# The last stage of a weighted-sum and matrix kernel: four adds on another engine, other pieces of the weights and of the loads

## The chip, the cores and the metric

One Trainium2 chip, 1 core. The metric is the time of one execution on the device in microseconds, the median of several runs.

## The reference

```python
h = sigmoid(einsum('bts,st->bs', x, W1) + b1)   # x: 1024 x 24 x 1024, W1: 1024 x 24
y = h @ W2.T + b2                               # W2: 1024 x 1024, y: 1024 x 1024
```

All of it is float32; x alone is 100.7 MB, W2 4.2 MB and y 4.2 MB.

## The kernel before

The work is cut into four stages, 0 to 3 (STAGES, line 25). A stage takes 512 rows of b (four tiles of 128) and 512 columns of s (four columns of 128): stages 0 and 1 the first 512 rows, stages 2 and 3 the others. Stages 0 and 2 hold the first half of s; their products with W2 and b2 are kept in y ("keep"). Stages 1 and 3 hold the second half; theirs are added to y and stored ("last").

In a stage, h before the sigmoid is a sum over 24 t, made on two ways. The last of the t (17 or 18) come as ring loads: SP loads x for one t into one of five ring slots (line 333); PE turns each 128 x 128 tile into PSUM (line 368), and DVE multiplies by the column of W1 and adds to acc (line 504). A unit is that work for one load and one column: four tiles, or two where the load is of two row tiles only. The first 6 or 7 t are parts (54 in all, numbered 0 to 53 over the stages): SP loads 128 x 2 x 512 elements, 512 KB, into one of seven nat slots (line 327), POOL multiplies by W1 (line 672) and adds up (line 680), and PE turns the sum in natural units ("n"), which DVE adds to acc (line 502). In stage 3 parts 40 to 46 are for the first two row tiles (f0), 47 to 53 for the others (f1).

In stages 2 and 3 some t, the fourth number of a line of STAGES, are loaded in two parts of 512 KB, all the first halves (row tiles 0 and 1) ahead of all the second halves. So the first half of the rows is done, goes through the sigmoid on ACT (lines 620 and 625) and can enter its products while the second half is loading. h is held as a high part, rounded by ACT, and a low part, which DVE subtracts from it (line 519); W2 likewise. A product, one of 8 per stage (a row tile and 512 columns of the output), is 12 matmul steps of high x high, low x high and high x low (line 467), and one more for b2 where it is kept. SPREAD (line 32) says how many of these steps are put between which units: (stage, first unit, end, steps). So PE's order is written out by hand: a unit, then the steps due after it. The four products of the first half of stage 3 run between its last units; DVE adds them to y (line 538). The last four products, 48 steps, run after all units (line 420), in banks of their own; NARROW = 24 says that the last 24 units use only three of the five banks of the units, so that two are free for these.

The order of the loads is SP's program: for each ring load, first the parts that are placed there (the lists of places in STAGES), each with a wait until its nat slot is free, then the ring load, with a wait until PE has turned the load that used its slot. W2 comes in two pieces into y as a buffer (lines 336 and 339), behind the ring loads W2_LOADS of stage 0; PE turns it in 16 pieces of four tiles behind the units W2S (line 397), ACT keeps the high parts (line 582) and DVE makes the low ones (line 511). Half of the pieces has 512 of the 1024 columns of W2 for all its rows, so each row piece is 2 KB. PE fills a wait by idle transposes where FILL says so (line 356): 8 ahead of unit 348, which is unit 72 of stage 3, the first of its second half. At the end SP stores each finished product of stage 3 (line 343). The first two row tiles' stores, and those of stages 0 and 1, go by ACT's queue (line 612).

## Time and profile before

| | |
|---|---|
| median of 3 runs | 306.35 us (306.14 to 306.36) |
| the profiled execution | 305.98 us |
| its span, first to last instruction | 304.2 us |
| busy share: PE, DVE, POOL, ACT | 84%, 81%, 79%, 19% |
| mean granted clock of TensorE | 0.961 |
| HBM read and written | 104.97 MB and 4.19 MB |

Busy time is one number for the whole span; which engine or queue ends a stretch is seen in the slices, the chain of waits and the timeline. Times within the span count from its first instruction. The profiled execution is one run, with 1.8 us around its span.

### The profile page before, as it was taken

What the parts mean: (1) busy time and instruction counts of PE and PEld (TensorE: products, weight loads), DVE (VectorE), ACT (ScalarE), POOL (GpSimd) and SP (SyncE); (2) the same over time, 40 slices, a digit from 0 to 9 for tenths busy, and PEclk for the clock granted to TensorE, in tenths of its full rate; (3) what the DMA queues carried; (4) which work ended last, traced back from release to release, by engine and by line L of the source; (5) the groups of instructions that cost most, each with busy time, mean ns of one, the idle gap of its engine ahead of it and who ended that gap; (6) DMA issues with size and microseconds to landing.
All of it is one profiled execution on the core that took longest, in us unless ns stands there. A gap on an engine that the chain in (4) does not pass through costs nothing.

```text
span 304.2 us, 4878 instructions
## 1 busy us (share of the span) xinstructions
PE 256.7 (84%) x1697; PEld 217.3 (71%) x1697; DVE 246.7 (81%) x464; ACT 57.1 (19%) x99; POOL 240.0 (79%) x109
## 2 busy tenths in 40 slices
PE   0809687898198999999789779998999989899995
PEld 0709577787094878888678658886888868788684
DVE  0306979899588968878999969999998989899953
ACT  4103213422016100010060000040151010500130
POOL 2599999305799999999993999999993997989500
PEclk9978979999789999999799979999999999999999
DMA  7999999999999999999999999999999999999103
GB/s 229 392 387 386 386 387 386 386 387 387 387 387 386 385 387 385 387 386 386 386 386 386 387 396 387 397 381 388 387 386 403 388 387 386 386 387 363 63 34 138
DMA packets 56411, 109.47 MB, mean 360 GB/s; under 512 B 3642, under 2 KB 3650, under 8 KB 56388
## 3 DMA queue, kind: packets, MB, share of 16 engines
q1 hardware_dynamic: 55792, 107.06, 95.8%
q10 hardware_dynamic: 596, 2.11, 1.7%
q8 instruction: 13, 0.21, 0.3%
q14 instruction: 10, 0.08, 0.1%
HBM read 104.97 MB, written 4.19 MB: 359 GB/s over the span
## 4 chain that ended last, share of the span: by engine, by line
PE 39%; POOL 23%; DMA 19%; issue 11%; DVE 3%; ACT 2%; SPq 1%; POOLq 1%; DVEq 0%; ACTq 0%
PE xbank L368 20%; PE pbank L467 14%; POOL nat L680 12%; POOL nat L672 11%; DMA ring<-in_r_x 11%; DMA nat<-in_r_x 8%; PE pbank L420 2%; PE xbank L420 2%; DVE acc L504 2%; ACT hbank L625 1%; POOLq L167 1%; PE pbank L457 1%; DVE h_lo L519 1%; ACT h_hi L620 1%; SPq L327 1%
## 5 line engine op out<-in xcount | busy, mean ns | idle before, releaser
L504 DVE SCALAR_TENSOR_TENSOR acc<-xbank,w,acc 128x256 f32<-128x256 f32 (+1 forms) x360 | 197.3, 597 | 29.6 <-PE xbank L368 25.5
L368 PE MATMUL xbank<-ident,ring 128*128 128x128 f32 x1104 | 175.8, 282 | 32.4 <-DMA ring<-in_r_x 27.2
L368 PEld LDWEIGHTS xbank<-ident,ring 128*128 128x128 f32 x1104 | 139.7, 145 | 63.2 <-DVE acc L504 17.4
L672 POOL TENSOR_TENSOR nat<-nat,w1all 128x1024 f32<-128x1024 f32 x54 | 128.1, 2378 | 36.3 <-DMA nat<-in_r_x 32.9
L680 POOL TENSOR_TENSOR nat<-nat 128x1024 f32<-128x1024 f32 x46 | 109.4, 2378 | 3.6
L467 PE MATMUL pbank<-w_hi,h_hi 128*128 128x512 f32 x112 | 52.1, 465 | 1.1 <-DVE y L538 0.9
L467 PE MATMUL pbank<-w_lo,h_hi 128*128 128x512 f32 x112 | 50.4, 450 | 0.0
L467 PE MATMUL pbank<-w_hi,h_lo 128*128 128x512 f32 x112 | 45.9, 455 | 0.0
L620 ACT ACTIVATE h_hi<-acc,b1col 128x256 fp32r<-128x256 f32 (+1 forms) x24 | 13.7, 572 | 81.5 <-DVE acc L504 81.4
L607 ACT COPY y<-pbank 128x512 f32<-128x512 f32 x16 | 9.4, 586 | 80.4 <-PE pbank L467 80.3
L467 PEld LDWEIGHTS pbank<-w_hi,h_hi 128*128 128x128 f32 x112 | 21.5, 192 | 2.5 <-ACT h_hi L620 1.3
L498 DVE TENSOR_SCALAR acc<-xbank,w 128x512 f32<-128x512 f32 x16 | 11.8, 744 | 12.6 <-PE xbank L368 12.6
L467 PEld LDWEIGHTS pbank<-w_lo,h_hi 128*128 128x128 f32 x112 | 21.6, 193 | 0.4
L467 PEld LDWEIGHTS pbank<-w_hi,h_lo 128*128 128x128 f32 x112 | 19.1, 190 | 0.0
L368 PE MATMUL xbank<-ident,nat 128*128 128x128 f32 x64 | 11.8, 299 | 6.5 <-POOL nat L680 6.5
L502 DVE TENSOR_TENSOR acc<-xbank,acc 128x256 f32<-128x256 f32 x32 | 12.3, 418 | 4.1 <-PE xbank L368 4.0
L519 DVE TENSOR_TENSOR h_lo<-hbank,h_hi 128x256 fp32r<-128x256 f32 (+1 forms) x24 | 12.2, 508 | 3.7 <-ACT hbank L625 3.1
L368 PEld LDWEIGHTS xbank<-ident,nat 128*128 128x128 f32 x64 | 9.0, 156 | 8.4 <-issue 6.3
L582 ACT CAST w_hi<-pbank 128x512 fp32r<-128x512 f32 x16 | 9.4, 586 | 27.8 <-PE pbank L397 27.8
L625 ACT ACTIVATE hbank<-acc,b1col 128x256 f32<-128x256 f32 (+1 forms) x24 | 13.1, 545 | 5.7 <-DVE h_lo L519 4.7
L397 PE MATMUL pbank<-ident,y 128*128 128x128 f32 x64 | 10.2, 283 | 2.5 <-DVE w_lo L511 2.1
L577 ACT COPY w1all<-pbank 128x512 f32<-128x512 f32 x14 | 8.2, 585 | 18.8 <-PE pbank L386 18.8
(37 smaller groups left out, 94.5 us busy)
## 6 DMA issues: line engine op xcount, KB each, us to landing
ring<-in_r_x SPq DMA_DIRECT2D x44, 1024.0 KB, 12.9
nat<-in_r_x SPq DMA_DIRECT2D x54, 512.0 KB, 11.9
ring<-in_r_x SPq DMA_DIRECT2D x50, 512.0 KB, 11.7
y<-in_L_rec_W SPq DMA_DIRECT2D x2, 2048.0 KB, 11.5
out_y<-y ACTq DMA_DIRECT2D x4, 512.0 KB, 6.3
out_y<-y SPq DMA_DIRECT2D x8, 256.0 KB, 2.1
w<-in_L_rec_W SPq DMA_DIRECT2D x1, 96.0 KB, 2.5
nat<-in_L_rec_b ACTq DMA_DIRECT2D x3, 4.0 KB
```

Source lines behind the costliest of these rows:

```text
L368: mm = pe.transpose(xbank[xbank_of(u)][:, a * P:(a + 1) * P], tile, ident[:, :])
L397: mm = pe.transpose(pbank[m % 2][:, j * P:(j + 1) * P], w2_half[:, oh * JT + j, c % NC * P:(c % NC + 1) * P], ident[:, :])
L420: mm = pe.matmul(tail_bank(n)[:, :], a[:, c, j * P:(j + 1) * P], w[:, STAGES[LAST][1] + c, cols], start=c == 0 and k == 0, stop=last and k ...
L467: mm = pe.matmul(pbank[n % 2][:, :], a[:, c, rows], w[:, STAGES[i][1] + c, cols], start=r == 0, stop=r == per - 1)
L498: nc.vector.tensor_scalar(total, bank, weight, None, ALU.mult).then_inc(unit_added, 1)
L502: nc.vector.tensor_tensor(total, bank, total, ALU.add).then_inc(unit_added, 1)
L504: nc.vector.scalar_tensor_tensor(out=total, in0=bank, scalar=weight, in1=total, op0=ALU.mult, op1=ALU.add).then_inc(unit_added, 1)
L519: nc.vector.tensor_tensor(h_lo[:, c, rows], h_held(i, p), h_hi[:, c, rows].bitcast(F32), ALU.subtract).then_inc(h_lo_ready, 1)
L620: nc.scalar.activation(h_hi[:, c, rows], acc[:, c, rows], ACT.Sigmoid, bias=bias).then_inc(h_hi_ready, 1)
L625: nc.scalar.activation(h_held(i, p), acc[:, c, rows], ACT.Sigmoid, bias=bias).then_inc(h_ready, 1)
L672: nc.gpsimd.tensor_tensor(slot, slot, row, ALU.mult).then_inc(nat_weighed, 1)
L680: nc.gpsimd.tensor_tensor(slot, slot, nat[:, (m - 1) % NATS, :, :], ALU.add).then_inc(nat_added, 1)
```

## The change

Five things are changed together. The four products of the first half of stage 3 are no longer added to y by DVE: ACT copies each from PSUM into a nat slot that is free by then, and POOL, after its last part, adds it to y; SP waits for POOL's count for these four stores. W2 is loaded by halves of its rows, each row whole (4 KB), behind ring loads 4 and 11 instead of 0 and 9, and its pieces are turned four units later. Stage 2 loads 8 t in two parts instead of 11, stage 3 15 instead of 14. All lists of places, the units at which natural sums are turned, SPREAD, FILL and NARROW (41) are new. The low parts of stage 3's first half go by the common rule, five units and more after their sums, instead of right behind them.

```diff
 STAGES = (
-    (0, 0, 6, 0, (6, 16), (0,), (0, 1, 1, 1, 1, 3, 5, 5, 5, 6, 15, 17, 17, 17), "keep"),
-    (0, 4, 7, 0, (6, 16), (1,), (1, 1, 2, 2, 2, 4, 4, 5, 8, 10, 10, 10, 11, 13, 15), "last"),
-    (4, 0, 7, 11, (16, 27), (2, 0), (0, 5, 5, 5, 6, 6, 11, 16, 17, 21, 21, 21, 21, 26, 26), "keep"),
-    (4, 4, 7, 14, (13, 30), (0, 2), (5, 6, 9, 11, 15, 17, 17, 23, 23, 27), "last"),
+    (0, 0, 6, 0, (9, 11), (0,), (1, 1, 2, 2, 2, 4, 6, 8, 8, 8, 9, 11, 12, 12, 12, 17), "keep"),
+    (0, 4, 7, 0, (6, 16), (1,), (1, 1, 2, 3, 3, 8, 9, 11, 12, 13, 13, 15, 15), "last"),
+    (4, 0, 7, 8, (7, 23), (2, 1), (2, 4, 4, 5, 6, 7, 10, 10, 14, 15, 18, 20, 22, 23, 24), "keep"),
+    (4, 4, 7, 15, (13, 30), (0, 2), (4, 4, 9, 13, 13, 17, 19, 22, 23, 27), "last"),
 )
...
 SPREAD = (
-    (1, 3, 53, 104),
-    (2, 0, 102, 92),
-    (2, 29, 90, 13),
-    (2, 80, 118, 21),
-    (3, 1, 24, 37),
-    (3, 26, 77, 38),
-    (3, 77, 116, 36),
-    (3, 84, 114, 1),
-    (3, 92, 131, 10),
+    (1, 3, 73, 104),
+    (2, 0, 105, 105),
+    (2, 25, 100, 16),
+    (2, 74, 93, 4),
+    (3, 2, 21, 29),
+    (3, 22, 70, 41),
+    (3, 73, 103, 29),
+    (3, 89, 122, 2),
+    (3, 104, 131, 22),
 )
...
-FILL = {348: 8}
+FILL = {25: 8, 57: 4, 98: 8, 112: 2, 411: 14}
...
     TAIL = NC
-    NARROW = 24
+    NARROW = 41
     FREE = XBANKS - 2
...
-    W2_LOADS = (0, 9)
-    w2_v = W2.rearrange("(j p) s -> p j s", p=P)
+    W2_LOADS = (4, 11)
+    w2_v = W2.rearrange("(h j p) s -> h p j s", p=P, j=JT)
...
         y_added = sem("y_added")
+        part_moved = sem("part_moved")
+        pool_added = sem("pool_added")
         group_stored = [sem(f"group_stored{n}") for n in range(2)]
...
-        w2_half = y[:, :, :].rearrange("p j (a n) -> p (j a) n", n=BANK)
-        def w2_piece(m):
-            n, r = divmod(m, OH * NC)
-            return n, n * NC + r % NC, r // NC
+        MOVED = OH * CUT
+        MOVES = len(parts) - pools[LAST]
+        def moved_to(n):
+            return nat[:, (MOVES + n // HALF) % NATS, n % HALF, :]
...
         SETS = {q: q for q in range(EARLY)}
-        SETS.update({32 + q: EARLY + q for q in range(SETN - EARLY)})
+        SETS.update({37 + q: EARLY + q for q in range(SETN - EARLY)})
...
-        W2S = {7 + 3 * m if m < SC else 41 + 3 * (m - SC): m for m in range(OH * SC)}
+        W2S = {11 + 3 * m if m < SC else 45 + 3 * (m - SC): m for m in range(OH * SC)}
...
                     if i == 0 and at == W2_LOADS[0]:
-                        sp.dma_start(w2_half, w2_v[:, :, :BANK]).then_inc(w2_loaded[0], 16)
+                        sp.dma_start(y[:, :, :], w2_v[0]).then_inc(w2_loaded[0], 16)
                     if i == 0 and at == W2_LOADS[1]:
                         sp.wait_ge(w2_turned, SC)
-                        sp.dma_start(w2_half, w2_v[:, :, BANK:]).then_inc(w2_loaded[1], 16)
+                        sp.dma_start(y[:, :, :], w2_v[1]).then_inc(w2_loaded[1], 16)
             for n in range(OUTS):
                 j, cols = out_half(n)
-                sp.wait_ge(y_added, added_at[LAST] + n + 1)
+                if n < MOVED:
+                    sp.wait_ge(pool_added, n + 1)
+                else:
+                    sp.wait_ge(y_added, added_at[LAST] + n - MOVED + 1)
                 sp.dma_start(out_v[:, JT + j, cols], y[:, j, cols]).then_inc(stored, 16)
...
             def turn_w2(m):
-                n, c, oh = w2_piece(m)
-                if m % SC == 0:
+                n, c = divmod(m, SC)
+                if c == 0:
                     pe.wait_ge(w2_loaded[n], 16)
...
                 for j in range(JT):
-                    mm = pe.transpose(pbank[m % 2][:, j * P:(j + 1) * P],
-                                      w2_half[:, oh * JT + j, c % NC * P:(c % NC + 1) * P], ident[:, :])
+                    mm = pe.transpose(pbank[m % 2][:, j * P:(j + 1) * P], y[:, j, c * P:(c + 1) * P], ident[:, :])
                 mm.then_inc(w2_turned, 1)
...
-                    pe.wait_ge(y_added, added_at[LAST] + OH * CUT + n - 3)
+                    pe.wait_ge(part_moved, MOVED + n - 3)
                 if k == 0 and n == 0:
...
                         pe.wait_ge(part_kept, kept_at[back] + at + 1)
-                    if back >= 0 and fate[back] != "keep":
+                    if back == LAST:
+                        pe.wait_ge(part_moved, at + 1)
+                    elif back >= 0 and fate[back] != "keep":
                         pe.wait_ge(y_added, added_at[back] + at + 1)
...
             def split_w2(m):
-                _, c, oh = w2_piece(m)
-                cols = slice(oh * BANK, (oh + 1) * BANK)
+                n, c = divmod(m, SC)
+                cols = slice(n * BANK, (n + 1) * BANK)
                 dve.wait_ge(w_hi_ready, m + 1)
...
                     u = min(UNITS, max(u + 1 + narrow, sum_end(i, p) + 3 + 2 * narrow))
-                    if i == LAST and p < NC:
-                        u = part_end(LAST) + max(0, p - NC + 2)
                     lows.setdefault(u, []).append((i, p))
...
                     for g in range(outs_due(u - 2), outs_due(u - 1)):
-                        if fate[g // OUTS] != "keep":
+                        if g // OUTS != LAST and fate[g // OUTS] != "keep":
                             add_out(g // OUTS, g % OUTS, pbank[g % 2])
...
-            rest = range(outs_due(UNITS - 2), OUTS * LAST + OH * CUT)
-            if NARROW:
-                for g in rest:
-                    add_out(LAST, g - OUTS * LAST, pbank[g % 2])
             for piece in lows.get(UNITS, ()):
                 low_part(*piece)
-            if NARROW == 0:
-                for g in rest:
-                    add_out(LAST, g - OUTS * LAST, pbank[g % 2])
             for n in range(OH * CUT, OUTS):
...
             def high_w2(m):
-                _, c, oh = w2_piece(m)
+                n, c = divmod(m, SC)
                 act.wait_ge(w2_turned, m + 1)
-                nc.scalar.copy(w_hi[:, c, oh * BANK:(oh + 1) * BANK], pbank[m % 2][:, :]).then_inc(w_hi_ready, 1)
+                nc.scalar.copy(w_hi[:, c, n * BANK:(n + 1) * BANK], pbank[m % 2][:, :]).then_inc(w_hi_ready, 1)
...
+            def move_out(n):
+                if n % HALF == 0:
+                    act.wait_ge(nat_added, sums_made(MOVES + n // HALF + 1))
+                act.wait_ge(out_summed, OUTS * LAST + n + 1)
+                nc.scalar.copy(moved_to(n), pbank[n % 2][:, :]).then_inc(part_moved, 1)
...
                                 keep_out(g // OUTS, g % OUTS)
+                            elif g // OUTS == LAST:
+                                move_out(g % OUTS)
                         kept = outs
...
                         sigmoid(i, p)
+            for g in range(kept, OUTS * LAST + MOVED):
+                move_out(g - OUTS * LAST)
...
                     add_sum(m)
+            for n in range(MOVED):
+                j, cols = out_half(n)
+                pool.wait_ge(part_moved, n + 1)
+                pool.wait_ge(part_kept, kept_at[LAST - 1] + n + 1)
+                nc.gpsimd.tensor_tensor(y[:, j, cols], moved_to(n), y[:, j, cols], ALU.add).then_inc(pool_added, 1)
```

## Rows read from the trace of the kernel before

**Rows 1.** The page's slices, 40 of the span: PE's granted clock, GB/s

```profile
PEclk9978979999789999999799979999999999999999
...
GB/s 229 392 387 386 386 387 386 386 387 387 387 387 386 385 387 385 387 386 386 386 386 386 387 396 387 397 381 388 387 386 403 388 387 386 386 387 363 63 34 138
```

**Rows 2.** Table by windows, us: busy (x) of each engine, then clock, DMA, GB/s

```profile
278.00:286.00 8.00, 7.59 (x50) 5.95 (x49) 7.54 (x19) 0.00 (x0) 7.38 (x4) 1.00 0.54 199
```

**Rows 3.** End of the chain of waits: start us, us, what, count

```profile
299.60 1.37 PE pbank L420 x6
300.99 0.69 DVE y L538
```

**Rows 4.** Timeline of PE: start us, us, instructions [idle before <-releaser]

```profile
260.96 1.04 PE L356 MATMUL xbank<-ident 128*128 128x128 f32 x8
262.97 0.44 PE L368 MATMUL xbank<-ident,ring 128*128 128x128 f32 x2 [0.98 <-DMA ring<-in_r_x]
...
289.79 0.70 PE L420 MATMUL xbank<-w_hi,h_hi 128*128 128x512 f32 x2
```

**Rows 5.** Timeline of POOL, last stage

```profile
260.29 2.38 POOL L672 TENSOR_TENSOR nat<-nat,w1all 128x1024 f32<-128x1024 f32 x1 [0.18 <-DMA nat<-in_r_x]
...
271.07 2.39 POOL L672 TENSOR_TENSOR nat<-nat,w1all 128x1024 f32<-128x1024 f32 x1 [1.13 <-DMA nat<-in_r_x]
...
283.17 2.37 POOL L680 TENSOR_TENSOR nat<-nat 128x1024 f32<-128x1024 f32 x1
```

**Rows 6.** Groups by line and shape, 262 to 292 us: busy, mean ns

```profile
L368 PE MATMUL xbank<-ident,ring 128*128 128x128 f32 x112 | 20.4, 276 | 1.1 <-DMA ring<-in_r_x 1.0
```

**Rows 7.** Timeline of DVE, second half of the last stage

```profile
263.70 0.47 DVE L504 SCALAR_TENSOR_TENSOR acc<-xbank,w,acc 128x256 f32<-128x256 f32 x1
264.33 0.42 DVE L519 TENSOR_TENSOR h_lo<-hbank,h_hi 128x256 fp32r<-128x256 f32 x1 [0.15 <-ACT hbank L625]
264.68 9.44 DVE L504 SCALAR_TENSOR_TENSOR acc<-xbank,w,acc 128x256 f32<-128x256 f32 x23
274.04 0.68 DVE L538 TENSOR_TENSOR y<-pbank,y 128x512 f32<-128x512 f32 x1
274.63 1.26 DVE L504 SCALAR_TENSOR_TENSOR acc<-xbank,w,acc 128x256 f32<-128x256 f32 x3
...
281.22 4.52 DVE L504 SCALAR_TENSOR_TENSOR acc<-xbank,w,acc 128x256 f32<-128x256 f32 x11
286.13 0.76 DVE L502 TENSOR_TENSOR acc<-xbank,acc 128x256 f32<-128x256 f32 x2 [0.39 <-PE xbank L368]
286.81 1.65 DVE L504 SCALAR_TENSOR_TENSOR acc<-xbank,w,acc 128x256 f32<-128x256 f32 x4
...
289.05 0.48 DVE L504 SCALAR_TENSOR_TENSOR acc<-xbank,w,acc 128x256 f32<-128x256 f32 x1
```

**Rows 8.** Groups of DVE by line and shape, 0 to 90 us

```profile
L504 DVE SCALAR_TENSOR_TENSOR acc<-xbank,w,acc 128x512 f32<-128x512 f32 x66 | 46.4, 746 | 13.4 <-PE xbank L368 12.1
L511 DVE TENSOR_TENSOR w_lo<-pbank,w_hi 128x512 fp32r<-128x512 f32 x16 | 10.9, 682 | 0.0
```

**Rows 9.** Timeline of ACT, last stage

```profile
264.35 0.59 ACT L607 COPY y<-pbank 128x512 f32<-128x512 f32 x1
288.16 0.51 ACT L620 ACTIVATE h_hi<-acc,b1col 128x256 fp32r<-128x256 f32 x1 [23.22 <-DVE acc L504]
```

**Rows 10.** DMA queues on the page: packets, MB, share of 16 engines

```profile
q1 hardware_dynamic: 55792, 107.06, 95.8%
q10 hardware_dynamic: 596, 2.11, 1.7%
```

**Rows 11.** Table by windows around stage 2's start, PE first

```profile
176.00:178.00 2.00, 0.45 (x2) 0.02 (x1) 0.77 (x2) 0.00 (x0) 2.00 (x2) 1.00 1.04 410
178.00:180.00 2.00, 1.66 (x8) 1.38 (x9) 1.21 (x3) 0.00 (x0) 1.92 (x2) 0.71 1.05 388
180.00:182.00 2.00, 2.00 (x9) 1.77 (x8) 1.57 (x5) 0.00 (x0) 2.00 (x2) 0.50 1.05 386
```

## The prediction

> **What bounds the kernel now.** I read the slices first. The DMA moves 381 to 403 GB/s from the second slice of 40 to the 36th and little after the 37th [rows 1], so for some 280 of the 304.2 us the kernel is as long as its loads. From 278 to 286 us the mean is 199 GB/s [rows 2]: the loads run out there, and what follows is a tail that no load covers.
>
> The chain of waits says what the tail is: the last products, line 420, in one unbroken run, then an add [rows 3]. In the timeline of PE the first of them starts at 289.79 [rows 4]. From there to the end of the span is 304.2 - 289.79 = 14.4 us, in which PE never stands: 48 products at 1.37/6 = 0.228 us [rows 3], an add, a store. This part stays. So the time is: when the last load lands, plus the lag from there to the tail's first product, plus 14.4 us.
>
> When does the last load land? POOL waited for two loads, until 260.29 and 271.07 [rows 5]. By the code these are parts 49 and 51, eight loads of 512 KB apart: 10.78/8 = 1.348 us each. PE stood until 262.97 for the first load of the last stage's second half [rows 4], two loads after part 49 (2.7 us, which agrees). Behind it come 13 loads of the ring and 3 parts for POOL, so the last lands at E = 262.97 + 16 x 1.348 = 284.5. The tail starts 5.2 us after that. This lag is what the change can reach.
>
> What makes the lag? Three things end close together. POOL ends its last add at 285.5 [rows 5], and the last twelve units come after that sum. PE does 60 units and, by SPREAD, 50 products after 262.97. A transpose costs (1.04 - 0.27)/7 = 0.11 us [rows 4, 6], so this is 120 x 0.11 + 50 x 0.228 = 24.6 us; without a wait PE would be through at 287.6. DVE is the fullest. From 264.68 on it runs almost without idle, at (274.04 - 264.68)/23 = 0.407 us per unit, 0.34 per natural unit (two in 286.13 to 286.81), 0.35 per low part, and 0.59 for each add of a product to y (274.04 to 274.63) [rows 7]. The last unit of PE needs the bank of the fourth-last, which DVE freed at 289.05 + 0.48 = 289.53; 0.26 us later the tail began. Counted from 263.70: 53 units x 0.407, 4 x 0.34, one low part 0.35 and three adds x 0.59 are 25.1 us, with 0.07 for the length of the last and 0.26 that gives 289.1. The real start is 0.7 later; part of that is DVE's wait of 0.39 for the POOL sum [rows 7].
>
> **The change, part by part.** *Last stage, 15 t in two parts.* The second half now has 15 ring loads, 64 units and, by the new SPREAD, 53 products. Behind its first load come 14 ring loads and 4 parts, so that load lands 18 x 1.348 = 24.3 us ahead of the new last landing E', where it was 21.6 ahead of E. PE then needs 128 x 0.11 + 53 x 0.228 = 26.2 us and could be through at E' + 1.9 (before: E + 3.1). DVE starts 0.73 us after the landing as before (262.97 to 263.70) and has, to the fourth-last unit, 57 x 0.407 + 4 x 0.34 + 4 low parts x 0.35 = 26.0 us. No add is left in it. That is E' - 23.5 + 26.0 + 0.07 + 0.26 = E' + 2.8 for the start of the tail. The last load sets the same limit: five units of DVE after it, about E' + 2.8. With the same 0.7 us of small waits as before I get E' + 3.5, against E + 5.2: 1.7 us. Best case, no waits: 2.4. Worst: all of it lost again in waits, 0.
>
> Are the engines ready at that earlier point? In the last stage PE has 160 tiles and 70 products ahead of it, for 168 and 72 before: 33.6 us of work for 34.9. DVE has 8 x 0.746 + 60 x 0.407 + 4 x 0.34 = 31.8 for 33.1 (12 and 56 of the two sizes [rows 7, 8]), with the low parts moved behind it. The time is 2.7 us shorter. PE had 2.0 us to spare (from 260.96, where the fill stood [rows 4]) and keeps 0.6; DVE comes out about level. If either is late by up to 1 us, the gain shrinks by that.
>
> *Adds to POOL.* Four adds of 0.59 us leave DVE, three of them before the tail; that is in the count above. ACT copies each product instead, 0.59 us [rows 9], and it stands idle for 23 us there. POOL adds 512 elements, half of its 1024 at 2.38 [rows 5]: 1.2 us, four in 4.8. Part 53 lands five loads ahead of E', at E' - 6.7, and needs 4.8 us, so POOL is free at E' - 1.9 and the last of the four is done near E' + 5. Its store has over 10 us until the end: cost nothing; if POOL were 10 us late it would show in full. New wait: the tail's third and fourth products wait for the third and fourth copy. By SPREAD the fourth product ends at unit 129, six units ahead of the tail, and ACT copies it between two sigmoids: 0, at most 0.6 us, with all of PE queued behind it. The second sigmoid comes 0.6 later and has 12 products (2.7 us) of cover. The low parts at units 74 to 80 no longer make DVE stand for ACT; the product that needs the fourth high part is at unit 84, so nothing waits.
>
> *POOL's last parts.* Part 51 now stands ahead of 12 loads, before of 10; with parts 52 and 53 the f1 sum is ready at E' - 1.9 instead of E + 1.0. That removes the 0.39 us wait; DVE is next.
>
> *W2 by halves of its rows.* Rows of 4 KB instead of 2 KB, the same 4.19 MB: eight loads' worth, 10.8 us of DMA. No load of this trace is long and has 4 KB rows. The nearest rows are the stores of queue q10: 1.7% x 16 x 304.2 us / 596 = 139 ns per packet of 3540 bytes, against 84 ns per 1919 bytes on q1 [rows 10], about 10% less per byte, 7 to 13% with the rounding of the 1.7. Those are writes. Bounds 0 and 1.4 us; I take 0.6, and all of it moves E', as the DMA never idles. The Trainium skill, "DMA: Bandwidth & Descriptors", section "Bandwidth", says that the HBM side, some 358 GB/s, binds such loads; then longer rows would give nothing and the sum would be 304.6. The trace does not agree: most slices show 386 [rows 1]. The same section gives a fixed cost of about 3 cycles per packet beside 32-byte beats: my estimate from it is 131 cycles for 134, 0.24 us, and the sum 304.4. Both lie within the forecast.
>
> *Early loads, fills, stage 2.* The new places move W2 behind the fifth ring load and the natural sum of stage 0 forward. The loads are the same bytes and SP's queue runs far ahead, so nothing, if the queue stays full (rival 2). Of the fills 22 transposes remain, in stages 0 and 1, where PE waits for loads anyway; 411 lies past the last unit, 399, and is never issued. Stage 2 has 12 units less and DVE about 0.9 us less: covered by the loads.
>
> **Sum.** -1.7 - 0.6 = -2.3 us: 305.98 of the profiled execution becomes 303.7. The median of the runs is 306.35, 0.37 above it, so I forecast 304.0. What can be told from no change here is 0.2%, 0.6 us.
>
> **Rivals.** 1. *Three banks.* NARROW = 41 lets 41 units instead of 24 share three banks, so PE and DVE wait for each other more often. For: both are nearly full there, and the 0.7 us fell in the 24 units. Against: DVE shows no idle between 281 and 286 [rows 7]. At 0.07 us per unit the waits are 2.9 instead of 0.7, and little of the tail's gain is left: 305.4 to 306.4. Chance 0.17.
> 2. *Slower: the queue runs dry in stage 0.* PE stands at unit 45 until W2's second half lands; with 44 x 512 KB up to it, at 1.348 us each from about 4 us on, that is near 64 us. SP cannot load past the fifth ring slot; behind W2 stand nine such loads, 12 us. Then DVE needs 4 x 0.746 + 1.33 x 0.682 = 3.9 us per ring load [rows 8] against the DMA's 2.7, and falls 1.2 us behind on each of the six to the end of the stage, 7 us; parts for POOL fill some 5 us. It decides where those 7 us find less than half of that cover: each us in which the DMA idles adds one to 304.0, so 3.5 us give 307.5. Chance 0.12.
> 3. *The clock falls.* The fill at the boundary is gone. From 176 to 178 us PE was busy for only 0.45 us, and the granted clock then was 0.71 and 0.50 (1.2 GHz) for two stretches of 2 us [rows 11], worth (0.29 + 0.50) x 2 = 1.6 us of PE. Here that would give 305.6. Against: 1.0 us of standing at 262 left it at 1.00 [rows 1, 4]. Chance 0.08.
> 4. *More.* No waits, and W2 at its upper bound: 302.5. Chance 0.08. The forecast, 303.2 to 304.9, keeps 0.55.
>
> **Numbers.** Faster by over 0.2% are the forecast, rival 4, over half of rival 1 and half of 3: 0.75. Same: 0.10. Slower: 0.15, rival 2 and a part of 1. The range 302.4 to 306.6 holds all but rival 2 and small parts of 1 and 3.
>
> **What would show it.** Right: slices at 386 GB/s or more to the end of the loads, their end 0.6 us earlier; the tail's first product 1.7 to 2 us closer to the last landing; no add on DVE between the last stage's units; POOL's fourth add over 8 us before the end. Wrong: a slice below 380 in the first third (rival 2), DVE idle in the last 41 units (1), PEclk under 1.00 after the boundary (3), line 420 not in one run.

## The result and the profile after

The changed kernel takes 305.80 us, the median of 19 runs (305.28 to 306.82), against 306.37 for the kernel before (19 runs, 306.14 to 306.73). The ratio is 0.9985, 95% interval 0.9979 to 0.9991: faster by 0.57 us between the medians, 0.3 to 0.6 by the interval, where I had forecast 2.3. The profiled execution took 305.28 us with a span of 303.4 us, 0.8 less than the span before; it is the fastest of the 19.

The slices of the page, PE's granted clock and GB/s, answer to [rows 1]; the row of its queue q1 to [rows 10]:

```profile
PEclk9987599799997989999999999999999999999999
...
GB/s 215 385 388 401 388 386 386 396 393 386 387 387 388 385 387 386 387 387 386 387 385 385 388 396 388 396 386 387 387 386 402 389 387 387 384 387 332 107 46 138
...
q1 hardware_dynamic: 54736, 107.06, 95.9%
```

From the second slice to the 36th none is below 384 GB/s, and in the last quarter every digit of the clock is a 9 (1.00 in the windows of the last stage). Two other things are to be seen. The first slice is lower than before, 215 for 229. And three slices, the 4th, 8th and 9th, in which W2's two loads fall, are higher: 401, 396 and 393, where [rows 1] have 386, 386 and 387. Of the 1056 packets fewer 1024 are W2's, whose rows are twice as long.

The table by windows, us, busy (x) of each engine, then clock, DMA share and GB/s, answers to [rows 2]:

```profile
278.00:286.00 8.00, 8.00 (x58) 7.09 (x57) 7.97 (x21) 0.59 (x1) 7.92 (x6) 1.00 0.33 121
```

121 GB/s for 199: the bulk of the loads ends earlier, and PE, DVE and POOL are all busy to the brim in these 8 us. The last load nevertheless lands later, at 284.56 for 284.30 (its semaphore's sixteenth step).

Timeline of PE, against [rows 4] (start us, us, instructions, [idle before <-releaser]):

```profile
264.69 0.41 PE L374 MATMUL xbank<-ident,ring 128*128 128x128 f32 x2 [1.39 <-DMA ring<-in_r_x]
...
272.83 0.41 PE L374 MATMUL xbank<-ident,ring 128*128 128x128 f32 x2 [0.44 <-DMA ring<-in_r_x]
...
287.74 1.55 PE L374 MATMUL xbank<-ident,ring 128*128 128x128 f32 x8
289.05 0.71 PE L425 MATMUL xbank<-w_hi,h_hi 128*128 128x512 f32 x2
```

The tail starts at 289.05, 0.74 earlier than in [rows 4], and 4.49 us behind the last landing, where it was 5.49 (289.79 - 284.30). PE stood twice for a load in the last stage's second half, 1.83 us in all, and from 272.83 to the tail it never stands. The groups by shape of that stretch, 272.83 to 289.05 (count | busy, mean ns):

```profile
L374 PE MATMUL xbank<-ident,ring 128*128 128x128 f32 x72 | 13.1, 276 | 0.4 <-DMA ring<-in_r_x 0.4
L474 PE MATMUL pbank<-w_hi,h_lo 128*128 128x512 f32 x13 | 6.0, 480 | 0.0
L474 PE MATMUL pbank<-w_hi,h_hi 128*128 128x512 f32 x8 | 3.8, 478 | 0.0
L474 PE MATMUL pbank<-w_lo,h_hi 128*128 128x512 f32 x8 | 3.8, 469 | 0.0
L374 PE MATMUL xbank<-ident,nat 128*128 128x128 f32 x8 | 1.4, 272 | 0.0
```

80 transposes and 29 products; by the prices of the forecast (0.11 and 0.228) that is 15.4 us, and it took 16.2. Half of the excess lies at the very end: the last eight transposes, four units, take 1.31 us from 287.74 to the tail, for 0.88 by their price. Each of these four units starts 0.055 to 0.057 us after DVE has ended the unit three before it, whose bank it needs. Up to there no unit but one starts so.

Timeline of DVE, against [rows 7]:

```profile
273.28 11.97 DVE L511 SCALAR_TENSOR_TENSOR acc<-xbank,w,acc 128x256 f32<-128x256 f32 x28 [0.60 <-PE xbank L374]
285.17 0.88 DVE L509 TENSOR_TENSOR acc<-xbank,acc 128x256 f32<-128x256 f32 x2
285.96 1.72 DVE L511 SCALAR_TENSOR_TENSOR acc<-xbank,w,acc 128x256 f32<-128x256 f32 x4
287.65 0.76 DVE L509 TENSOR_TENSOR acc<-xbank,acc 128x256 f32<-128x256 f32 x2
288.32 0.87 DVE L511 SCALAR_TENSOR_TENSOR acc<-xbank,w,acc 128x256 f32<-128x256 f32 x2
```

Timeline of POOL, against [rows 5]; line 698 is the four new adds:

```profile
268.68 2.39 POOL L680 TENSOR_TENSOR nat<-nat,w1all 128x1024 f32<-128x1024 f32 x1 [0.59 <-DMA nat<-in_r_x]
...
280.75 2.39 POOL L688 TENSOR_TENSOR nat<-nat 128x1024 f32<-128x1024 f32 x1
283.10 3.75 POOL L698 TENSOR_TENSOR y<-nat,y 128x512 f32<-128x512 f32 x3
288.79 1.29 POOL L698 TENSOR_TENSOR y<-nat,y 128x512 f32<-128x512 f32 x1 [1.93 <-ACT nat L611]
```

Timeline of ACT, against [rows 9]; line 611 is the copy of a product for POOL:

```profile
281.60 0.59 ACT L611 COPY nat<-pbank 128x512 f32<-128x512 f32 x1 [5.69 <-PE pbank L474]
...
287.74 0.46 ACT L629 ACTIVATE hbank<-acc,b1col 128x256 f32<-128x256 f32 x1
288.14 0.57 ACT L611 COPY nat<-pbank 128x512 f32<-128x512 f32 x1
```

DVE has no add of a product left there, and the wait of 0.39 for POOL's sum is gone. Its 28 units take 0.4275 us each, for 0.407 in [rows 7]: it now keeps PE's pace, up to the last units, where PE waits for it. POOL ends its sum at 283.14, not 285.54, and the four adds (1.25 to 1.29 us each) at 290.08. The chain of waits ends as in [rows 3]: the tail's products in one run, then an add.

```profile
298.85 1.37 PE pbank L425 x6
300.24 0.69 DVE y L542
```

From the tail's first product to the end of the span it is 14.35 us, for 14.4. So the 0.8 us of the span are -1.0 of lag, +0.26 of last landing and -0.05 of tail.

### The profile page after: what moved, and what is told of

It is laid out like the page before. It is cut to its first block, busy times and chain, and to the rows that moved or that the text cites. A ratio compares the mean times of both kernels' runs of the same rounds, so it can differ in the third digit from the quotient of the medians.

```text
span 303.4 us, 4892 instructions
## 1 busy us (share of the span) xinstructions
PE 258.5 (85%) x1711; PEld 220.0 (73%) x1711; DVE 244.4 (81%) x452; ACT 58.9 (19%) x103; POOL 245.0 (81%) x113
## 4 chain that ended last, share of the span: by engine, by line
PE 52%; DMA 34%; DVE 5%; issue 5%; SPq 2%; ACT 1%; DVEq 0%
DMA ring<-in_r_x 29%; PE xbank L374 27%; PE pbank L474 17%; DMA y<-in_L_rec_W 6%; DVE acc L511 3%; PE pbank L425 2%; PE xbank L425 2%; PE pbank L403 1%; SPq L330 1%; PE pbank L392 1%; DVE w_lo L518 1%; PE pbank L464 1%; PE xbank L362 1%; ACT hbank L629 1%; SPq L336 1%
## 5 line engine op out<-in xcount | busy, mean ns | idle before, releaser
L374 PE MATMUL xbank<-ident,ring 128*128 128x128 f32 x1104 | 179.4, 283 | 26.2 <-DMA ring<-in_r_x 23.8
L374 PEld LDWEIGHTS xbank<-ident,ring 128*128 128x128 f32 x1104 | 141.4, 145 | 56.5 <-issue 18.6
L474 PE MATMUL pbank<-w_lo,h_hi 128*128 128x512 f32 x112 | 52.2, 466 | 0.0
L474 PE MATMUL pbank<-w_hi,h_lo 128*128 128x512 f32 x112 | 47.9, 464 | 0.0
L403 PE MATMUL pbank<-ident,y 128*128 128x128 f32 x64 | 10.9, 297 | 12.2 <-DMA y<-in_L_rec_W 9.9
L474 PEld LDWEIGHTS pbank<-w_hi,h_lo 128*128 128x128 f32 x112 | 20.0, 193 | 0.0
L403 PEld LDWEIGHTS pbank<-ident,y 128*128 128x128 f32 x64 | 7.9, 151 | 14.0 <-DMA y<-in_L_rec_W 10.5
L392 PE MATMUL pbank<-ident,w 128*128 128x128 f32 x56 | 10.6, 322 | 1.5 <-DVE w_lo L518 1.5
## 6 DMA issues: line engine op xcount, KB each, us to landing
y<-in_L_rec_W SPq DMA_DIRECT2D x2, 2048.0 KB, 15.4
```

Source lines behind the costliest of these rows:

```text
L374: mm = pe.transpose(xbank[xbank_of(u)][:, a * P:(a + 1) * P], tile, ident[:, :])
L392: mm = pe.transpose(pbank[q % 2][:, a * P:(a + 1) * P], row, ident[:, :])
L403: mm = pe.transpose(pbank[m % 2][:, j * P:(j + 1) * P], y[:, j, c * P:(c + 1) * P], ident[:, :])
L474: mm = pe.matmul(pbank[n % 2][:, :], a[:, c, rows], w[:, STAGES[i][1] + c, cols], start=r == 0, stop=r == per - 1)
```

## The experiments

One table for all of them. The landing is that of the last load of x; as each load steps its semaphore sixteen times, once per DMA engine, the mean of the sixteen stands beside the last. The lag is from the last landing to the tail's first product. Median and ratio come from repeated runs, the other columns from one profiled execution, so that small differences in these mean little alone.

| kernel | median us | ratio to before, 95% | last landing | mean of 16 | tail starts | lag |
|---|---|---|---|---|---|---|
| before | 306.37 | 1 | 284.30 | 280.53 | 289.79 | 5.49 |
| changed | 305.80 | 0.9985 (0.9979 to 0.9991) | 284.56 | 280.31 | 289.05 | 4.49 |
| w2_rows | 306.03 | 0.9993 (0.9984 to 1.0001) | 284.31 | 280.22 | 289.83 | 5.52 |
| w2_cols | 306.29 | 1.0005 (0.9996 to 1.0013) | 285.35 | 280.77 | 289.88 | 4.53 |
| pool_adds | 307.51 | 1.0041 (1.0028 to 1.0053) | 284.72 | 280.45 | 289.99 | 5.27 |
| dve_adds | 307.49 | 1.0036 (1.0022 to 1.0049) | 284.90 | 280.19 | 291.40 | 6.50 |
| parts_early | 306.71 | 1.0014 (1.0006 to 1.0023) | 284.59 | 280.66 | 290.49 | 5.90 |
| narrow24 | 306.17 | 0.9996 (0.9987 to 1.0004) | 284.72 | 280.25 | 289.77 | 5.05 |
| dense | 305.36 | 0.9971 (0.9961 to 0.9981) | 284.93 | 280.11 | 289.34 | 4.41 |
| dense_parts | 305.53 | 0.9975 (0.9965 to 0.9985) | 284.68 | 279.97 | 288.96 | 4.28 |
| dense_nofill | 305.56 | 0.9978 (0.9969 to 0.9988) | 285.00 | 280.16 | 289.33 | 4.33 |
| hybrid | 304.87 | 0.9956 (0.9943 to 0.9968) | 284.37 | 280.06 | 288.65 | 4.28 |
| early_back | 304.99 | 0.9965 (0.9952 to 0.9979) | 285.39 | 280.35 | 289.95 | 4.56 |
| w2_at4 | 304.75 | 0.9951 (0.9938 to 0.9964) | 283.67 | 279.64 | 287.98 | 4.31 |
| spread73 | 304.79 | 0.9950 (0.9937 to 0.9962) | 284.03 | 279.72 | 288.34 | 4.31 |
| new_places | 305.40 | 0.9969 (0.9959 to 0.9980) | 285.13 | 280.33 | 289.46 | 4.33 |
| ring_first | 305.31 | 0.9966 (0.9954 to 0.9979) | 284.70 | 280.07 | 289.04 | 4.34 |

The kernel before had a median of 306.23 to 306.32 beside the experiments. early_back's profiled execution, at 306.29 us, lies 1.2 us above its five other runs (304.84 to 305.09); its row shows the lateness in the last landing.

### One part of the change at a time

**w2_rows**: the kernel before, with W2 loaded by halves of its rows.

```diff
-    w2_v = W2.rearrange("(j p) s -> p j s", p=P)
+    w2_v = W2.rearrange("(h j p) s -> h p j s", p=P, j=JT)
...
-                        sp.dma_start(w2_half, w2_v[:, :, :BANK]).then_inc(w2_loaded[0], 16)
+                        sp.dma_start(y[:, :, :], w2_v[0]).then_inc(w2_loaded[0], 16)
...
```

> The kernel before with one part of the change alone: W2 by halves of its rows (4 KB pieces), all places as before. The forecast's step (the DMA saves 0.6 us and the last landing moves with it): last load lands near 283.7 instead of 284.3 in the profile, time 0.6 us less (ratio 0.998). Rival (the last landing belongs to one DMA engine that lags behind the other fifteen, and its lag changes by more than W2 saves): the bulk of the loads ends 0.5 to 0.8 us earlier, but the last landing stays within 0.4 us of 284.3 and the time within 0.3 us of before.

**w2_cols**: the changed kernel, with the halves of W2's columns as before.

```diff
-    w2_v = W2.rearrange("(h j p) s -> h p j s", p=P, j=JT)
+    w2_v = W2.rearrange("(j p) s -> p j s", p=P)
...
-                        sp.dma_start(y[:, :, :], w2_v[0]).then_inc(w2_loaded[0], 16)
+                        sp.dma_start(w2_half, w2_v[:, :, :BANK]).then_inc(w2_loaded[0], 16)
...
```

> The kernel after with W2 again by columns (2 KB pieces), at the new places. Forecast's step: 0.6 to 0.8 us slower than after, last landing later by as much. Rival (one lagging DMA engine decides): within 0.3 us of after, the last landing moving by less than 0.4 us, though the bulk of the loads ends 0.5 to 0.8 us later.

Alone the rows brought 0.2 us with an interval that includes nothing, which is the rival's case; in the changed kernel taking them away cost 0.5 (306.29 against 305.80), a little less than the forecast's step. The table by windows, 10 to 40 us, in which the first half of W2 lands in the changed kernel and in w2_cols, first of the kernel before:

```profile
10.00:40.00 30.00, 18.71 (x125) 17.47 (x125) 16.40 (x24) 6.61 (x12) 26.19 (x12) 0.87 1.05 387
```

The same of the changed kernel:

```profile
10.00:40.00 30.00, 18.69 (x116) 18.08 (x115) 13.69 (x20) 5.27 (x9) 27.65 (x12) 0.77 1.05 392
```

And of w2_cols:

```profile
10.00:40.00 30.00, 18.50 (x117) 17.90 (x116) 13.81 (x20) 5.28 (x9) 27.90 (x12) 0.77 1.05 388
```

Between the last two, at the same DMA share, the rows give 4 to 5 GB/s of 387 in these 30 us, 0.3 to 0.4 us, and the second half adds its part (slices 8 and 9 above). In the trace's packets a 4 KB one took 164.4 ns and a 2 KB one 88.6 on the mean, so W2's 1024 long packets save 1024 x (2 x 88.6 - 164.4)/16 = 0.8 us per engine. What comes of it depends on the place: by the packets of q1 the first 32 MB were there 0.57 us earlier in the changed kernel than in w2_cols, but only 0.33 us earlier in w2_rows (where a 4 KB packet took 167.6 ns) than in the kernel before. For the new places the term was sized about right. The Trainium skill, "Perfetto Trace Analysis", section "Roofline", says that a core that is alone can pull more than its 358 GB/s share, up to what its 16 DMA engines give; the slices at 386 to 401 agree with that, and not with a memory side that binds at 358.

**pool_adds**: the kernel before, with the copies on ACT and the adds on POOL.

```diff
-                    if back >= 0 and fate[back] != "keep":
+                    if back == LAST:
+                        pe.wait_ge(part_moved, at + 1)
+                    elif back >= 0 and fate[back] != "keep":
...
+            for n in range(MOVED):
+                j, cols = out_half(n)
+                pool.wait_ge(part_moved, n + 1)
+                pool.wait_ge(part_kept, kept_at[LAST - 1] + n + 1)
+                nc.gpsimd.tensor_tensor(y[:, j, cols], moved_to(n), y[:, j, cols], ALU.add).then_inc(pool_added, 1)
```

> The kernel before with the four adds on POOL alone, all places as before. DVE theory (three adds of 0.59 us stand on the path): the tail's first product starts 0.7 to 1.8 us earlier, time 0.7 us or more less. Rival (POOL's last sum, ready at 285.5, releases the last twelve units, which take DVE 4.1 us whatever went before): tail start within 0.3 us of 289.8, time within 0.3 us of before.

Slower than before by 1.3 us, where neither expectation had it. Its timeline of PE, where line 432 is the tail's products:

```profile
285.89 0.63 PE L380 MATMUL xbank<-ident,nat 128*128 128x128 f32 x4 [0.42 <-POOL nat L698]
...
291.54 0.50 PE L432 MATMUL pbank<-w_hi,h_hi 128*128 128x512 f32 x1 [0.61 <-ACT nat L621]
```

And its timeline of ACT, the fourth copy:

```profile
290.91 0.58 ACT L621 COPY nat<-pbank 128x512 f32<-128x512 f32 x1
```

With three adds less DVE is early, and PE waits for POOL's sum instead: the tail starts no sooner. Then PE stands inside the tail, as the fourth copy runs at 290.91, behind two sigmoids in ACT's queue. In the changed kernel it ran at 288.14, ahead of the tail, and the wait that I had bounded by 0 to 0.6 is 0.

**dve_adds**: the changed kernel, with the four adds on DVE as before.

```diff
+            for g in range(outs_due(UNITS - 2), OUTS * LAST + OH * CUT):
+                add_out(LAST, g - OUTS * LAST, pbank[g % 2])
...
-                    pe.wait_ge(part_moved, MOVED + n - 3)
+                    pe.wait_ge(y_added, added_at[LAST] + OH * CUT + n - 3)
```

> The kernel after with the four adds back on DVE, all places as after. Theory (with the sum of POOL early, DVE's work sets the tail, so each add of 0.59 us before it counts): tail start 1.2 to 1.8 us later than after's, time 1.2 to 1.8 us more. Rival (the wait for the load at 272.8 and PE's pace decide, DVE follows): 0.4 us or less.

1.7 us slower than the changed kernel, as its theory had it. Timeline of DVE:

```profile
289.40 0.42 DVE L502 TENSOR_TENSOR acc<-xbank,acc 128x256 f32<-128x256 f32 x1
289.75 0.68 DVE L535 TENSOR_TENSOR y<-pbank,y 128x512 f32<-128x512 f32 x1
```

An add stands between the last units. The adds on POOL pay in the changed kernel and lose in the kernel before; the earlier parts alone lost as well (next run), and the 15 t alone were not run.

**parts_early**: the kernel before, with the last POOL parts loaded earlier.

```diff
-    (4, 4, 7, 14, (13, 30), (0, 2), (5, 6, 9, 11, 15, 17, 17, 23, 23, 27), "last"),
+    (4, 4, 7, 14, (13, 30), (0, 2), (5, 6, 9, 11, 15, 17, 18, 21, 22, 26), "last"),
```

> The kernel before with only the last parts for POOL moved forward (places 17, 18, 21, 22, 26 instead of 17, 17, 23, 23, 27). Theory (POOL's sum at 285.5 released the last units): POOL ends near 283, and then DVE with its three adds is the limit, 289.1 by the count of the forecast: tail start 0.4 to 0.8 us earlier for the same last landing. Rival (DVE was the limit already): POOL ends near 283 all the same, tail start within 0.2 us of before.

Slower by 0.4 us, against both expectations. POOL ended its sums at 284.60 instead of 285.54, not near 283, and the tail started 0.7 us later than before, 5.90 us behind the last landing. DVE, with the adds still between its units, has no idle time from 281.81 to the tail, so the earlier sum had nothing to release. That the ring loads, which now come behind the moved parts, made it later is likely but was not tried.

**narrow24**: the changed kernel with NARROW = 24 for 41.

```diff
-    NARROW = 41
+    NARROW = 24
```

> The kernel after with NARROW = 24 as before, so that units 95 to 111 of the last stage have five banks again. Rival 1 of the forecast (three banks cost waits): 0.3 to 1 us less than after. Forecast's reading (DVE is full, so banks cost nothing): within 0.2 us of after.

Slower than the changed kernel by 0.4 us, with intervals that just overlap. Where the number of banks changes PE waits for a bank (timeline of PE):

```profile
280.43 0.44 PE L374 MATMUL xbank<-ident,ring 128*128 128x128 f32 x2 [0.45 <-DVE acc L511]
```

My first rival (41 units on three banks make both engines wait) is not borne out: with 24 units on three banks the kernel is no faster.

### The lag

**dense**: the changed kernel with its last products in two stretches, begun and ended sooner.

```diff
-    (3, 73, 103, 29),
-    (3, 89, 122, 2),
-    (3, 104, 131, 22),
+    (3, 73, 97, 34),
+    (3, 97, 131, 19),
```

> The kernel after, with 34 instead of 24 of the product steps put beside the first 24 units of the last half (SPREAD 73 to 97), fewer beside the later ones. Theory (PE stood 2.3 us for loads in that stretch and then had 15.4 us of work left behind the load it awaited until 272.8): the waits for loads there shrink, tail start 0.4 to 0.7 us earlier than after's 289.05, then DVE is the limit; time 0.4 to 0.7 us less than after. Rival (DVE alone sets the pace there): no change within 0.2 us.

**dense_parts**: dense with the last two parts one place later (24 and 28 for 23 and 27).

```diff
-    (4, 4, 7, 15, (13, 30), (0, 2), (4, 4, 9, 13, 13, 17, 19, 22, 23, 27), "last"),
+    (4, 4, 7, 15, (13, 30), (0, 2), (4, 4, 9, 13, 13, 17, 19, 22, 24, 28), "last"),
```

> The kernel 'dense' with parts 52 and 53 placed one load later each (24 and 28), so that the load awaited at 272.8 lands one load sooner. Theory (the lag is set by DVE's work behind the loads that follow part 53, 1.63 us per load against 1.35 of DMA): 0.2 to 0.3 us less lag than dense, POOL's sum still in time (ready about 0.1 us ahead of the last landing). Rival (POOL's sum becomes the release again): 0.3 us or more slower than dense.

dense took 305.36, 0.4 us less than the changed kernel, as its theory had the time; dense_parts is the same as dense. Timeline of PE in dense:

```profile
265.23 0.41 PE L373 MATMUL xbank<-ident,ring 128*128 128x128 f32 x2 [0.62 <-DVE acc L510]
...
289.34 0.71 PE L424 MATMUL xbank<-w_hi,h_hi 128*128 128x512 f32 x2
```

The two waits for loads (1.83 us) are gone, one of 0.62 for a bank is left, and the timeline marks no idle time of PE in the 24.1 us from there to the tail. Yet the tail starts no earlier, and the lag is 4.41, hardly less than 4.49 (the changed kernel's profiled execution is its fastest, dense's is 0.3 us above its median, so what part of the 0.4 us lies in the lag these two executions do not tell). Timeline of DVE in dense:

```profile
272.95 0.94 DVE L510 SCALAR_TENSOR_TENSOR acc<-xbank,w,acc 128x256 f32<-128x256 f32 x2 [0.20 <-PE xbank L373]
274.08 11.70 DVE L510 SCALAR_TENSOR_TENSOR acc<-xbank,w,acc 128x256 f32<-128x256 f32 x29 [0.20 <-PE xbank L373]
```

Up to 274.08 DVE stands six times 0.20 us for PE, which has the denser products there. From then on its 29 units take 0.403 us each, its own price (0.407 in [rows 7]), and most of PE's units that follow another unit directly start 0.055 us after DVE has ended one. With the waits for loads gone, DVE is full and sets the pace of the rest, again as the theory had it; in the changed kernel, at 0.4275 us per unit, it did not.

### The early loads and products

**hybrid**: dense, with stages 0 and 1 (loads, places of W2, first entry of SPREAD, no fills) as before.

```diff
-    (0, 0, 6, 0, (9, 11), (0,), (1, 1, 2, 2, 2, 4, 6, 8, 8, 8, 9, 11, 12, 12, 12, 17), "keep"),
-    (0, 4, 7, 0, (6, 16), (1,), (1, 1, 2, 3, 3, 8, 9, 11, 12, 13, 13, 15, 15), "last"),
+    (0, 0, 6, 0, (6, 16), (0,), (0, 1, 1, 1, 1, 3, 5, 5, 5, 6, 15, 17, 17, 17), "keep"),
+    (0, 4, 7, 0, (6, 16), (1,), (1, 1, 2, 2, 2, 4, 4, 5, 8, 10, 10, 10, 11, 13, 15), "last"),
...
-    (1, 3, 73, 104),
+    (1, 3, 53, 104),
...
-FILL = {25: 8, 57: 4, 98: 8, 112: 2, 411: 14}
+FILL = {}
...
-    W2_LOADS = (4, 11)
+    W2_LOADS = (0, 9)
...
```

> The run dense with the loads, W2 places and products of stages 0 and 1 as before and without fills; the last two stages as in dense, W2 by rows. Theory (the new early places take back a part of what the rows give, since dense's last landing is 284.93 although after's W2 rows are worth 0.8 us of landing): last landing 284.1 to 284.5, tail start 288.5 to 288.9, time 304.6 to 305.1 us. Rival (the early places are worth nothing either way; the last landing only varies from kernel to kernel with the one DMA engine that lags): within 0.25 us of dense, 305.1 to 305.6. Second rival (the rows of W2 give their part only at the new places, as the run w2_rows hints, where they gave 0.2 to 0.3): last landing 285.2 or later and 305.8 us or more.

**early_back**: the same edit on the changed kernel itself, so that the last stage keeps its SPREAD:

```diff
-    (3, 73, 97, 34),
-    (3, 97, 131, 19),
+    (3, 73, 103, 29),
+    (3, 89, 122, 2),
+    (3, 104, 131, 22),
```

(from hybrid to early_back).

> The changed kernel with stages 0 and 1 alone as before (loads, W2 places, the first entry of SPREAD, no fills). Theory (the early places cost 0.5 us and the denser products of the last stage 0.4, each by itself): 305.2 to 305.5 us, last landing 284.0 to 284.4, the 16 landings of the last load on the mean within 0.2 us of those of the changed kernel. Rival (the early places cost nothing by themselves, hybrid's gain over dense came with the denser products): 305.6 to 305.9, as the changed kernel. Second rival (the early places are all, the denser products nothing): 304.8 to 305.1.

hybrid is 0.5 us faster than dense, and early_back 0.8 faster than the changed kernel: the new early places, which I had costed at nothing, cost that much. hybrid and early_back differ by less than their intervals, so the denser products are worth 0.1 us without the early places and 0.4 with them; early_back came out where its second rival had it. Its late landing belongs to the one late execution named above, and does not speak on the landing that was expected.

**dense_nofill**: dense without the fills.

```diff
-FILL = {25: 8, 57: 4, 98: 8, 112: 2, 411: 14}
+FILL = {}
```

> The run dense without the fill transposes of stages 0 and 1. Theory (they stand where PE waits for loads): the same time as dense within 0.25 us, 305.1 to 305.6, the same slices of GB/s, and a granted clock in the first ten slices that is lower by at most 0.1 in single slices. Rival (they hold up PE's clock early, and the loads' ring depends on PE): a slice below 380 GB/s in the first third, last landing later by 0.3 us or more, 305.7 or more.

**w2_at4**: hybrid with W2's loads at the changed kernel's places.

```diff
-    W2_LOADS = (0, 9)
+    W2_LOADS = (4, 11)
...
```

> The run hybrid with W2's two loads behind the fifth and the twelfth ring load, as in the changed kernel, and its turning four units later; the natural loads and all else as in hybrid. Theory A (what the early places cost is W2's later start): 305.2 to 305.5 us, a later last landing than hybrid's 284.37 by 0.3 to 0.6. Theory B (it is the natural loads' places): within 0.2 us of hybrid, 304.7 to 305.1.

The fills neither cost nor bring anything that shows (305.56 without, 305.36 with, intervals overlap), and W2's place costs nothing: w2_at4, at 304.75, has the lowest median of all, with hybrid and spread73 within the noise. Three runs then brought what was left into w2_at4, one by one.

**spread73**: the first entry of SPREAD.

```diff
-    (1, 3, 53, 104),
+    (1, 3, 73, 104),
```

> w2_at4 with the first entry of SPREAD as in the changed kernel, so that stage 1 takes up its products over twenty units less. Theory (the natural loads' places cost): within 0.2 us of w2_at4, 304.6 to 305.0. Rival (the entry costs): 305.3 to 305.6.

**new_places**: the lines of stages 0 and 1 as in the changed kernel.

```diff
-    (0, 0, 6, 0, (6, 16), (0,), (0, 1, 1, 1, 1, 3, 5, 5, 5, 6, 15, 17, 17, 17), "keep"),
-    (0, 4, 7, 0, (6, 16), (1,), (1, 1, 2, 2, 2, 4, 4, 5, 8, 10, 10, 10, 11, 13, 15), "last"),
+    (0, 0, 6, 0, (9, 11), (0,), (1, 1, 2, 2, 2, 4, 6, 8, 8, 8, 9, 11, 12, 12, 12, 17), "keep"),
+    (0, 4, 7, 0, (6, 16), (1,), (1, 1, 2, 3, 3, 8, 9, 11, 12, 13, 13, 15, 15), "last"),
```

> w2_at4 with the natural loads of stages 0 and 1, and stage 0's columns of splits, as in the changed kernel; the first entry of SPREAD as before, no fills. Theory (these places cost all of it): 305.3 to 305.6 us, as dense_nofill. Rival: 304.6 to 305.0, as w2_at4.

**ring_first**: only four of the first five natural loads one place later, as in the changed kernel, so that a load of the ring comes first.

```diff
-    (0, 0, 6, 0, (6, 16), (0,), (0, 1, 1, 1, 1, 3, 5, 5, 5, 6, 15, 17, 17, 17), "keep"),
+    (0, 0, 6, 0, (6, 16), (0,), (1, 1, 2, 2, 2, 3, 5, 5, 5, 6, 15, 17, 17, 17), "keep"),
```

> w2_at4 with its first five natural loads one place later, so that a ring load comes first, as in the changed kernel; all else as in w2_at4. Theory A (the first microseconds cost: from 4 to 6 us the changed kernel moved 299 and 336 GB/s, the kernel before 373 and 371): 305.0 to 305.4 us and a first slice below 225 GB/s. Theory B (it is the places later in stages 0 and 1): within 0.2 us of w2_at4, 304.6 to 305.0.

spread73 is as w2_at4 (304.79). new_places took 305.40 and ring_first 305.31: nearly the whole cost comes with the order of the very first loads. The table by windows, 4 to 6 us, of the kernel before, which loads a natural part first:

```profile
4.00:6.00 2.00, 0.00 (x0) 0.00 (x0) 0.00 (x0) 0.98 (x1) 0.00 (x0) 1.00 1.02 372
```

Of the changed kernel, which loads a ring slot first:

```profile
4.00:6.00 2.00, 0.00 (x0) 0.00 (x0) 0.00 (x0) 0.70 (x1) 0.00 (x0) 1.00 1.02 317
```

Of w2_at4, a natural part first:

```profile
4.00:6.00 2.00, 0.00 (x0) 0.00 (x0) 0.00 (x0) 1.34 (x2) 0.00 (x0) 1.00 1.04 384
```

And of ring_first:

```profile
4.00:6.00 2.00, 0.00 (x0) 0.00 (x0) 0.00 (x0) 1.85 (x2) 0.00 (x0) 1.00 0.99 336
```

The DMA engines are as busy in both cases (share 0.99 to 1.04), but move less. It holds in all 17 kernels: 368 to 393 GB/s in the eight that load a natural part first, 314 to 339 in the nine that load a ring slot first. The forecast's condition, a queue that stays full, was met; what fell is the rate of a full queue. 336 for 384 GB/s over 2 us is 0.25 us at 387, and this is not made up later: by the packets of q1 ring_first has its first 8 MB 0.27 us behind w2_at4 and its first 100 MB 0.38 us behind. All 17 kernels part the same way, with 8 MB there at 23.67 to 23.83 us in the eight and at 23.94 to 24.20 in the nine. The medians of w2_at4 and ring_first differ by 0.56. The rest shows in the last landing, as one slow DMA engine (see below), and was not traced to a cause.

## Why the prediction missed

Forecast: -1.7 of lag, -0.6 of W2, 0 elsewhere, in all -2.3 us. Measured: about -1.0 of lag, -0.5 of W2 and +0.5 to +0.8 of the early places, which sums to -0.7 to -1.0 where the medians show -0.57. Two steps failed, each by about 0.7 us: the early loads, put at nothing, and the lag.

- **What bounds the kernel** held: loads to 284 us, a lag, a fixed tail (14.35 us). The last landing before was at 284.30, not at the 284.5 of the count, so that the lag to be cut was 5.49, not 5.2.
- **Early loads: "nothing, if the queue stays full"** failed: early_back, which takes the early places back, is 0.8 us faster than the changed kernel. I asked only whether the queue runs dry. It did not, as no slice from the second to the 36th is below 384, but the order of the first loads lowered the rate at the start, and ring_first shows that this order alone costs 0.56 us. The first slice of [rows 1] against that of the changed kernel (229 and 215 GB/s) is where it can be read.
- **The lag: "with the same 0.7 us of small waits as before"** failed by 0.7 us of 1.7. I counted DVE from the first load of the second half and let PE come out with 1.6 us in hand. PE was held up by more than that. By the trace's single instructions it took up that load's units at 259.75, 24.8 us ahead of E', and came to the tail 29.3 us later, for work sized at 26.2. Of the 3.1 us more, 2.3 lie between the starts at the two loads it stood for (1.83 of them marked as idle), 0.4 at the last four units, where it waits for banks that DVE frees, and 0.4 in the rest: two transposes and a product in turn take 0.455 us, for 0.448 by their prices. E' - 24.8 + 26.2 + 3.1 is E' + 4.5, the lag measured. So PE set the pace up to the last four units, and there DVE's bank released the tail, as in the forecast's count, only later. dense, with the waits for loads removed, shows that a better order of products wins little more, as DVE then is full from 274 us on.
- **W2 by rows: 0.6 us** was sized about right for the new places (0.5 between w2_cols and the changed kernel) and too high for the rows alone (0.2 in w2_rows). "All of it moves E'" did not show in the profiles, in which E' came out 0.26 later: the sixteen landings of the last load are 0.22 earlier on the mean, but one engine's comes last, whose place varies from kernel to kernel (284.93 in dense with the early places, 284.37 in hybrid without them).
- **Adds to POOL** held: no add left on DVE, adds of 1.25 to 1.29 us for 1.2, POOL free at E' - 1.4 for E' - 1.9, the last add at E' + 5.5 for E' + 5, and no wait of PE for a copy. **POOL's last parts**: the 0.39 us wait is gone.
- **Rivals**: none is what happened. The queue did not run dry, the clock stayed at 1.00 in the last stage without its fill, 24 units on three banks instead of 41 made it no faster (narrow24), and rival 4 did not come about. That the order of loads alone could change the rate stood in none of them.

## What to carry to other kernels

In a kernel as long as its loads, cost a new order of the loads too, the very first ones included: compare GB/s in the first microseconds, not only whether the queue is full. When one engine's work is taken away, sum up every engine that shares the stretch with the price of the mixed stream, and add the waits that the order itself makes; here PE, which was to have time in hand, set the pace because it stood for loads, and with these waits removed (dense) DVE set it. Parts of a change that lose alone (pool_adds, parts_early) can pay together, and a part that looks neutral can hide their gain: w2_at4 keeps the rows and the adds, has the last products as in dense, goes back to the old first loads, and runs at 0.9951 (0.9938 to 0.9964) of the kernel before.

## What the runs showed of the hardware

**The first loads.** In the trace's packets of 4 to 5 us, a 2 KB packet took 84.6 to 86.5 ns on the mean in before, hybrid, w2_at4 and spread73, and 99 to 112 ns in the changed kernel, new_places and ring_first. Why a ring load at the head makes those around it slower was not found out.

**One late DMA engine.** In every profile fifteen of the sixteen landings of the last load lie before 282.3 us and the sixteenth 2.4 to 3.9 us later. In the kernel before, the sixteenth is behind the median of the sixteen by 1.0 us at 18 us, 1.4 at 62, 2.7 at 209 and 4.1 at the end. It grows in steps of about 1 us, near 160, 200, 228 and 260 us, and close to each of these the instruction queue q14 has a packet of 8 KB; others of these packets, near 49, 101 and 165 us, come without such a step. That these packets cause it was not tried. The Trainium skill, "DMA: Bandwidth & Descriptors", section "Latency and other measured facts", says that two of the sixteen engines are usually slower in traces, and guesses at a cause that belongs to DMAs issued by GpSimd; here SP issues the loads, and one engine stands out. As nothing waits on the mean of the engines but the tail waits on the last, two kernels with the same mean landing (dense 280.11, hybrid 280.06) end 0.5 us apart.
